# A 16-group transformer pipeline: written-out first and last turns, ones-matmuls in TensorE's queue, and first weights in three transfers

**Trace summary.** How to read it: one execution, slowest core, us unless ns; L and a number is a source line. 1 busy time by engine, 2 the same in 40 slices (tenths; PEclk the granted TensorE clock), 3 DMA queues, 4 the chain that set the end, 5 groups by cost and what they waited for, 6 DMA issues and landing times.

```text
span 1045.6 us, 18911 instructions
## 1 busy us (share of the span) xinstructions
PE 971.0 (93%) x6760; PEld 742.4 (71%) x6760; DVE 717.1 (69%) x1275; ACT 752.8 (72%) x2031; POOL 483.1 (46%) x391
## 2 busy tenths in 40 slices
...
PEclk9798999999999999999999999999999999989776
...
DMA packets 37116, 60.91 MB, mean 58 GB/s; under 512 B 10464, under 2 KB 13088, under 8 KB 36896
## 3 DMA queue, kind: packets, MB, share of 16 engines
...
HBM read 21.95 MB, written 4.19 MB: 25 GB/s over the span
## 4 chain that ended last, share of the span: by engine, by line
PE 86%; DVE 6%; ACT 3%; issue 2%; POOL 2%; DMA 1%; POOLq 0%; SPq 0%; DVEq 0%; ACTq 0%
PE psum L375 38%; PE psum L476 11%; PE psum L393 6%; PE psum L438 5%; PE psum L400 4%; PE psum L424 3%; PE psum L380 3%; PE psum L546 3%; PE psum L450 3%; DVE tmp L898 2%; PE psum L506 2%; PE psum L556 2%; PE psum L494 2%; POOL xm L972 1%; PE psum L552 1%
## 5 line engine op out<-in xcount | busy, mean ns | idle before, releaser
L989 POOL TENSOR_TENSOR rs<-st,rr 128x512 f32<-128x512 f32 x128 | 188.3, 1481 | 265.1 <-DVE st L920 253.0
L964 POOL TENSOR_TENSOR probs<-probs,rsum 128x512 f32<-128x512 f32 x128 | 146.0, 1141 | 205.6 <-DVE rsum L809 204.2
L621 ACT ACTIVATE probs<-psum,neg_max 128x128 f32<-128x128 f32 x512 | 180.7, 398 | 19.7 <-DVE neg_max L804 19.4
L593 ACT ACT_TABLE_LOAD x126 | 161.7, 1283 | 2.3
L920 DVE TENSOR_TENSOR_SCAN st<-decay,kv 128x512 f32<-128x512 f32 x128 | 156.2, 1232 | 0.2
L375 PE MATMUL psum<-xm,w_sb 128*128 128x256 f32 x512 | 125.1, 393 | 1.6 <-POOL xm L972 1.0
L621 ACT ACTIVATION_READ_ACCUMULATOR probs<-psum,neg_max 128x1 f32 x512 | 121.6, 238 | 0.0
L375 PEld LDWEIGHTS psum<-xm,w_sb 128*128 128x128 f32 x512 | 96.7, 194 | 31.8 <-issue 15.9
L375 PE MATMUL psum<-y,w_sb 128*128 128x256 f32 x512 | 117.2, 388 | 2.2 <-DVE y L837 2.2
L476 PE MATMUL psum<-hid,w_sb 128*128 128x256 f32 x512 | 113.1, 379 | 0.0
L375 PEld LDWEIGHTS psum<-y,w_sb 128*128 128x128 f32 x512 | 97.7, 193 | 19.0 <-issue 3.0
...
## 6 DMA issues: line engine op xcount, KB each, us to landing
vb<-vr SPq DMA_DIRECT2D x128, 256.0 KB, 7.4
...
```

Of the source, the lines that this page charges most:

```text
L593: sc.preload_act_table_set(table)
L621: last = fn(probs[:, u % PROBS, n, :], bank(g, f"s{u}")[:, n * P:(n + 1) * P], ACT.Exp, bias=neg_max[:, u % PROBS, n:n + 1], accum_out=sum ...
L964: tt(probs[:, u % PROBS, :, :], probs[:, u % PROBS, :, :], rsum[:, u % PROBS, :].unsqueeze(2).broadcast_to([P, 4, KEYS]), ALU.mult).then_i ...
L989: tt(rs[:, (RH * g + n) % RS, :], st[:, n % 2, :], flat(rr), ALU.mult).then_inc(rs_made.sem, 1)
```

**Old kernel.**

- Median of 3 runs: 1046.31 us (1045.92 to 1046.83)
- The profiled execution's own time: 1047.43 us
- Its span, first to last instruction: 1045.6 us
- Mean granted TensorE clock: 0.961 of 2.4 GHz

**Task.**

```python
h = concat([ctx, x], axis=1)                              # layer 0: cross attention, 16 heads of 16
q = x @ q_w + q_b;  k, v = split(h @ kv_w + kv_b)
a = softmax(where(mask, q @ k.T / 16, -inf)) @ v
y = rmsnorm(a @ out_w + out_b + x, postnorm_w)
x = gelu(y @ mlp_w1 + mlp_b1) @ mlp_w2 + mlp_b2 + x

xa = layernorm(x);  sx = shift(xa) - xa                   # layer 1: a recurrence over 64 positions
xxx = einsum(tanh((xa + sx * maa_x) @ maa_w1), maa_w2)
xk, xw, xv, xr, xg = xa + sx * (maa_stack + xxx)
w = exp(-exp(time_decay + tanh(xw @ td_w1) @ td_w2))
r, k, v, g = xr @ Wr.T, xk @ Wk.T, xv @ Wv.T, silu(xg @ Wg.T)
out_t = r_t (u * k_t v_t + s);  s = k_t v_t + w_t * s     # 32 heads of 8 x 8, state s
x1 = x + groupnorm(out) * g @ Wo.T
xc = layernorm(x1)
return x1 + sigmoid(xr2 @ Wfr.T) * (relu(xk2 @ Wfk.T)**2 @ Wfv.T)   # xk2, xr2: xc mixed with its shift
```

**Change tried.** Turns 0 to 3 and turns 15 to 20 get orders of their own on every engine (`PE_FIRST`, `PE_LAST` and so on), with the group written in each token; turns 4 to 14 keep the old orders. The same pieces run, each once, in another order. Groups 0, 1, 2, 13, 14 and 15 get banks of their own (`GROUP_BANK`). Ahead of 26 pieces (`WARM`) PE multiplies a bf16 tile of ones by itself, each time 128 x 128 by 512 columns, into the bank that the piece then overwrites: 154 such matmuls, 34 in the first turns, 2 in turn 4 and 118 in the last. They come before the piece's own waits, behind its wait for the bank. The first weights go in three transfers: q, then (behind h) k and `vec`, then (behind the mask and a row) v. ACT loads its first table at the start.

```diff
-W_PARTS = (("q", "v"), ("o", "w1"), ("maa1", "Wg"), ("Wfk", "Wfv"))
+W_PARTS = (("q", "q"), ("o", "w1"), ("maa1", "Wg"), ("Wfk", "Wfv"), ("k", "k"), ("v", "v"))
...
+GROUP_BANK = {
...
+FIRST_TURNS, LAST_TURN = 4, 15
+PE_FIRST = """0:q 0:k0 0:k1 0:sc0 0:v0 0:v1 0:tr0 0:sc1 0:bias 0:tr2 0:tr1 1:q 0:tr3 1:k0 0:tr5 0:va0 0:tr4 0:tr6 1:k1 0:tr7 0:va1 1:sc0 0:o 1:v0 0:rms 1:v1 0:w0
+0:w1 0:w2 0:c0 0:w3 0:c1 0:c2 0:c3 1:sc1 0:mean0 1:tr0 1:tr1 0:var0 1:tr2 2:k0 1:tr3 0:maa 0:xp 2:k1 0:td1 1:va0 1:tr4 0:V 1:tr6 1:tr5 0:K 0:R 1:tr7
+0:x4 1:va1 0:td2 1:o 2:q 0:G 0:coef 1:rms 2:sc0 1:w0 1:w1 1:w2 1:c0 1:c1 1:w3 1:c2 0:ga0 1:c3 2:v0 2:v1 1:mean0 0:ga1 2:tr1 0:cen 1:var0 2:tr2 3:k0
+0:gvar 2:sc1 2:tr0 1:maa 1:xp 3:k1 0:O 2:tr3 1:V 1:K 1:td1 2:va0 0:mean1 2:tr6 2:tr4 2:tr7 2:tr5 1:R 2:va1 1:x4 0:var1 1:td2 2:o 3:q 1:G 2:rms 3:sc0
+3:v0 2:w0 2:w1 2:c0 2:w2 2:w3 2:c1 2:c2 2:c3 1:ga0 2:mean0"""
...
+PE_LAST = """14:tr0 11:fk 13:var0 11:fr 14:tr1 12:coef 11:fv 12:ga1 13:maa 12:cen 13:xp 12:gvar 14:v1 13:td1 14:tr3 14:sc1 13:V 14:tr2 12:O 15:q 15:k0 13:K
+12:mean1 14:tr6 14:va0 13:td2 14:tr5 14:tr7 14:tr4 15:v0 14:va1 15:k1 14:o 13:R 13:x4 15:sc0 14:rms 12:var1 15:v1 14:w0 14:w1 14:w2 14:w3 14:c0 14:c1
+14:c2 14:c3 12:fk 15:tr1 14:mean0 13:ga0 13:G 12:fv 14:var0 15:tr2 13:coef 12:fr 13:ga1 15:tr0 14:maa 13:cen 14:xp 13:gvar 15:sc1 15:tr3 14:K 13:O
+14:V 13:mean1 15:va0 14:x4 15:tr6 15:tr4 15:tr5 15:tr7 14:td1 15:va1 13:var1 15:o 14:td2 14:G 15:rms 14:R 15:w0 15:w1 15:w2 15:c0 15:w3 15:c1 15:c2
+15:c3 15:mean0 14:ga0 15:var0 14:coef 13:fr 13:fk 15:maa 15:xp 13:fv 15:td1 15:V 15:x4 15:K 15:td2 14:ga1 15:R 14:cen 14:gvar 15:coef 15:G 14:O
+14:mean1 14:var1 15:ga0 14:fr 14:fk 15:ga1 15:cen 14:fv 15:gvar 15:O 15:mean1 15:var1 15:fk 15:fr 15:fv"""
+ACT_FIRST = """0:qt 0:row0 0:kt0 0:kt1 0:ex0 0:ex1 0:vv0 0:ex2 0:vv1 0:ex3 0:ex4 0:pt1 0:ex5 0:ex6 0:pt3 1:kt0 0:ex7 0:ev0 1:qt 0:pt5 0:pt7 1:kt1 0:first 0:ev1 1:ex1
...
+ACT_LAST = """14:ex7 15:qt 13:K 13:e1 14:ev0 14:pt7 13:decay 14:pt5 12:sq1 14:ev1 15:kt1 15:vv0 15:kt0 14:ysq 13:R 14:lna 12:lnr1 15:ex0 15:ex1 15:ex2 12:row1
...
...
+12:sx1 13:st4 12:xf0 13:st5 12:xf1 15:in1 13:kv7 14:x1 14:hm0 13:st6 14:ct0 15:in2 14:hv0 13:gate 15:in3 13:st7 14:nm0 13:bonus 15:pt2 14:sx0 14:z
+13:sum 12:fin 15:pt0 14:tm0 14:tm1 14:tm2 13:gn 15:mx4 15:mx5 13:og 14:tm3 15:in4 15:mx6 13:res 15:in5 13:hm1 15:mx7 15:in6 13:ct1 15:in7 14:tm4
+15:pt4 15:pt6 15:at0 13:hv1 15:at1 15:y 15:ysum 13:nm1 14:kv0 14:kv1 15:yn 14:kv2 14:kv3 14:st0 14:kv4 14:kv5 14:st1 14:st2 14:st3 14:st4 15:x1 15:hm0
+13:sx1 15:ct0 13:xf0 15:hv0 14:st5 13:xf1 15:nm0 14:kv6 15:sx0 15:z 14:st6 14:gate 14:kv7 15:tm0 15:tm1 15:tm2 13:fin 14:bonus 15:tm3 14:st7 15:tm4
+14:sum 14:gn 15:kv0 15:kv1 15:kv2 14:og 15:st0 15:kv3 14:res 14:hm1 15:st1 15:kv4 14:ct1 15:st2 14:hv1 15:st3 14:nm1 15:gate 15:st4 15:kv5 15:kv6
+14:sx1 15:st5 14:xf0 15:bonus 14:xf1 15:kv7 15:st6 15:st7 15:sum 14:fin 15:gn 15:og 15:res 15:hm1 15:ct1 15:hv1 15:nm1 15:sx1 15:xf0 15:xf1 15:fin"""
...
+13:rs3 15:pn0 13:rs4 15:pn1 12:act 15:pn2 13:rs5 13:rs6 13:rs7 12:fin 15:pn3 14:xm0 14:xm1 14:xm2 15:pn4 15:pn5 15:pn6 15:pn7 14:xm3 14:xm4 14:rk
+14:rs0 14:rs1 14:rs2 14:rs3 14:rs4 13:act 14:rs5 15:xm0 15:xm1 15:xm2 13:fin 14:rs6 14:rs7 15:xm3 15:xm4 15:rk 15:rs0 15:rs1 15:rs2 15:rs3 15:rs4
+15:rs5 15:rs6 15:rs7 14:act 14:fin 15:act 15:fin"""
...
+SP_FIRST = """0:h 0:loadk 0:mask 0:row0 0:loadv 0:row1 0:load0 0:s0 1:mask 0:xa 1:h 0:load1 2:h 1:row0 2:mask 1:xa 0:spread 3:mask 2:row0 1:s0 3:h 3:row0 2:xa 2:s0"""
...
+WARM = {(0, "q"): 11, (0, "sc0"): 3, (0, "va1"): 3, (0, "rms"): 2, (0, "var0"): 2, (0, "maa"): 4, (0, "xp"): 2, (1, "o"): 2, (2, "mean0"): 2, (2,
+        "var0"): 2, (15, "sc1"): 3, (13, "var1"): 2, (15, "mean0"): 6, (13, "fr"): 1, (15, "V"): 2, (14, "gvar"): 3, (14, "mean1"): 6, (14, "var1"):
+        15, (15, "ga0"): 2, (14, "fr"): 28, (15, "cen"): 3, (15, "O"): 15, (15, "mean1"): 5, (15, "var1"): 8, (15, "fk"): 19, (0, "k0"): 3}
...
+def turns(first, order, last):
+
+    pieces = tokens(order)
+    steady = [(i - lag, piece) for i in range(FIRST_TURNS, LAST_TURN) for lag, piece in pieces
+              if 0 <= i - lag < GROUPS and (piece not in ONCE or i == lag)]
+    return tokens(first) + steady + tokens(last)
 
...
-            bank = BANK[name]
+            bank = GROUP_BANK.get(g, {}).get(name, BANK[name])
...
+                elif piece == "loadk":
+                    load_weights(4)
+                    sp.dma_start(vec[:, :], VEC[:, :]).then_inc(ld_vec.sem, 16)
+                elif piece == "loadv":
+                    load_weights(5)
...
-            sp.dma_start(vec[:, :], VEC[:, :]).then_inc(ld_vec.sem, 16)
             load_weights(0)
...
+            def multiply_ones(n, to):
+
+                for _ in range(n):
+                    mm(to, ones_bf[:, :], ones_bf[:, :].unsqueeze(1).broadcast_to([P, 4, P]), start=True, stop=True)
...
+                if (g, piece) in WARM:
+                    pe.wait_ge(fills.sem, 1)
+                    multiply_ones(WARM[g, piece], opened(g, OPENS[piece][0]))
                 if piece in ("q", "k0", "k1", "v0", "v1"):
                     if g == 0:
-                        pe.wait_ge(ld_w[0].sem, 16)
+                        pe.wait_ge(ld_w[{"q": 0, "k": 4, "v": 5}[piece[0]]].sem, 16)
...
-            loaded = [None]
+            loaded = [LEARNT]
+            sc.preload_act_table_set(LEARNT)
```

More of the change, by code:

```diff
@@ new lines @@
+2:th 1:gsq 1:lng 2:tw 1:gu 3:pt3 3:ex4 2:V 3:vv1 3:ex5 3:ex6"""
+ACT_ORDER = """1:ex7 2:K 2:R 1:pt5 1:ev0 3:row1 1:pt7 2:e1 3:sq1 1:ev1 2:decay 3:lnr1 1:ysq 0:qt 0:kt1 0:kt0 1:lna 0:vv0 3:sh1 0:ex0 0:ex1 1:ge0 1:ge1 1:ge2 1:ge3
+0:ex2 0:ex3 2:G 1:sq0 1:lnr0 3:relu 1:sh0 3:tr 1:first 1:th 0:pt1 2:gsq 2:lng 0:row0 1:tw 0:vv1 2:gu 0:ex4 1:V 0:pt3 0:ex5 0:ex6"""
+ACT_LAST = """14:ex7 15:qt 13:K 13:e1 14:ev0 14:pt7 13:decay 14:pt5 12:sq1 14:ev1 15:kt1 15:vv0 15:kt0 14:ysq 13:R 14:lna 12:lnr1 15:ex0 15:ex1 15:ex2 12:row1
@@ new lines @@
+DVE_FIRST = """0:mask 0:mx0 0:mx1 0:mx2 0:in0 0:in1 0:pt0 0:mx3 0:in2 0:mx4 1:mask 0:pt2 0:in3 0:mx5 0:in4 0:mx6 0:in5 0:mx7 0:in6 0:fold0 0:in7 0:pt6 0:pt4 0:at0
+0:at1 1:mx0 1:mx1 1:mx2 0:y 1:mx3 0:ysum 0:yn 1:in0 0:fold1 0:fold2 1:in1 1:in2 0:x1 1:in3 0:hm0 1:mx4 0:ct0 1:mx5 0:hv0 0:nm0 1:in4 1:pt2 1:pt0 0:sx0
+0:z 1:mx6 1:in5 0:tm0 0:tm1 1:mx7 0:tm2 1:at0 1:in6 1:in7 1:pt4 0:tm3 1:pt6 2:mask 0:tm4 1:at1 1:y 0:kv0 0:kv1 0:st0 1:ysum 0:st1 1:yn 2:mx0 0:kv2
+0:kv3 0:kv4 0:st2 2:in0 0:kv5 2:mx1 2:mx2 0:kv6 0:st3 0:st4 0:kv7 2:in1 0:st5 2:mx3 0:st6 1:x1 0:gate 0:st7 1:hm0 0:bonus 2:in2 1:ct0 0:sum 1:hv0
@@ L71 @@
+2:pt2 1:nm0 2:in3 1:sx0 1:z 2:pt0 0:gn 2:mx4 2:mx5 1:tm0 0:og 1:tm1 2:mx6 1:tm2 1:tm3 2:in4 0:res 2:mx7 2:in5 0:hm1 2:in6 2:in7 3:mask 2:pt6 0:ct1
+2:pt4 2:at0 0:hv1 1:tm4 2:at1 1:kv0 1:st0 2:y 1:kv1"""
 DVE_ORDER = """2:ysum 4:nm1 3:kv2 3:st1 2:yn 3:st2 1:mx0 1:mx1 3:kv3 4:sx1 3:kv4 4:xf0 4:xf1 3:st3 3:st4 3:kv5 1:mx2 1:mx3 3:st5 3:kv6 2:fold1 3:kv7 1:in0 2:fold2
```

44 lines of the change are left out of this document (28 added, 16 removed), and 21 rows, old and new, of the table GROUP_BANK.

**After the run.** Run time went down by 2.4%.

The changed kernel takes 1020.53 us in the median of 4 runs (1020.27 to 1023.07), against 1046.57 us (1045.92 to 1048.27) before: a ratio of 0.9757 [0.9743, 0.9771], 26.0 us less. I had predicted 1008 us, with a range of 992 to 1027. The profiled execution's own time is 1023.07 us, so it stands 2.5 us above the median. Its span is 1021.2 us, 24.4 less than before's.

The account below looks back on a forecast made before the run. PE's work was taken to bound the middle, leaving 103 us of slack at the two ends. Gains of 25.5 us in the first part and 12.2 in the last, 37.7 in all, gave 1008 us from 1046.3, range 992 to 1027.

Parts of the forecast that it names:

- The first part: Start of the kernel up to turn 4: turn 4 at 165 us instead of 190.6, a gain of 25.5 us.
- the table load of 1.28 us: ACT's loads before its first Identity and in the chain behind the last `ga1`: each 1.28 us, counted as saved.
- The split of the transfer: First weights: 512 KB less ahead of h saves 1.2 us, `vec` some 0.4; `q` starts at 5.7 us.
- A one: One warming matmul on PE: 0.22 to 0.43 us, taken as 0.22, fitting into waits at full clock.
- The last part: From turn 15 to the end: 195.3 us instead of 207.5, 12.2 us won.
- end of `c3`: MLP of group 15: group 14's `td2`, `G` and `R` fill waits, so `c3` at 110.5 us instead of 114.7.
- from there to the first `kv`: From group 15's `c3` to its first `kv`: 27 us instead of 32, 5 us won.
- first `kv` to the last `ga1`: Group 15's scans: 27.5 us taken; 29.9 if `kv` waits for a running `rs` as before, 22.9 without blocking.
- `ga1` to the end: Final chain: 30.3 us instead of 35.2, as half pace and a table load, 4.9 us, go.
- seven instructions that lengthen that of 15: DVE among group 15's scans: 14's `og`, `res`, `hm1`, `ct1`, `hv1` and 15's `gate`, `bonus` add 4.2 us.
- the last part gives nothing: Rival, chance 0.16: the seven instructions, each met by an `rs`, cost up to 7 us more; 12 us eaten, 1020 us.
- clock did not stay low in the first softmax: Rival, chance 0.08, claimed the clock stays low there: some 10 us of half pace remain, 1018 us.

Follow-up runs that it names:

- sixth experiment: The changed kernel without the table load at ACT's start: 1022.46 us, ratio 0.9771.
- first two experiments: The changed kernel with the last turns put back to old orders, banks and no ones, 1025.18 us; then with the first turns put back instead, 1039.5 us.
- eighth experiment: The changed kernel with group 15's `K` copy ahead of 14's `gsq`, three `kv` ahead of `gn`, `st0` ahead of `og`, `G` ahead of `coef`: 1020.46 us.
- second: The changed kernel with turns 0 to 3 back to old orders, banks and no ones; three transfers and early table load stay: 1039.5 us, ratio 0.9925.
- fifth: The changed kernel with `vec` first and q, k and v in one transfer ahead of h again: 1025.11 us, ratio 0.98.
- ninth experiments: The eighth experiment's kernel without group 15's eight spread transfers of V, its `kv` using group 14's V: 1020.07 us, ratio 0.9744.
- twelfth: The eighth experiment's kernel with DVE's first two scans of group 15 right behind `kv0` and `kv1`: 1020.63 us, ratio 0.9761.
- third experiment: The changed kernel with all 154 ones taken out; orders, banks and transfers as changed: 1029.62 us, ratio 0.9844.
- seventh experiment: The changed kernel with POOL's `rs` of group 15 done on 64 of its 512 columns: 1019.14 us, ratio 0.975.
- tenth: The eighth experiment's kernel with three more ones ahead of group 1's `xp` and group 2's `tr3` ahead of group 3's `k1`: 1026.53 us, ratio 0.9803.

**Why the prediction came out as it did.**

**The first part was right.** `q` at 5.82 (5.7 predicted), full pace for `q` and `k0`, the scores at 12.79 (12) and 18.39 (17.5), `w0` at 40.97 (41), turn 4 at 167.39 (165): 23.2 us for 25.5. Other traces with the same first turns start turn 4 at 165.7 to 166.7; the changed kernel's had `k1` and `O` near 123 us below full pace. One term of it was wrong without harm: the table load of 1.28 us was hidden by `kt`. The split of the transfer was worth more than its 1.6 us of landing: without it PE idled 2.46 us between the ones and `q`, and `q` lost its full pace too. One bound was added up wrong, without weight: with all the slack left and 10 us won at the start the gain would be 12 us (190.6 less 46.1, 113 and 19.5), not 11.

**A one** costs 0.22 us at full pace: 15 of them take 3.40 us in the tail. The first eleven, from a standing start, take 4.19, or 0.38 each. That they fill waits was right, but only with orders whose waits lie where the ones hang: with the old orders they win nothing.

**The last part failed**, as a size: 2.2 us for 12.2 in the changed kernel's trace, 3.4 in the sixth experiment's, whose last turns are the same, and some 4 to 5 by the medians of the first two experiments. Term by term, from turn 15:

| | predicted | measured | sixth experiment | before |
|---|---|---|---|---|
| end of `c3` | 110.5 | 113.4 | 113.4 | 114.7 |
| from there to the first `kv` | 27 | 31.1 | 31.1 | 32.0 |
| first `kv` to the last `ga1` | 27.5 | 29.0 | 27.8 | 25.7 |
| `ga1` to the end | 30.3 | 31.8 | 31.8 | 35.2 |

*`c3`.* The waits were filled, as I said: PE's idle time before `c3` fell from 5.85 us to 2.58 (the first lines of the two fences of stretches), and the 2.5 us at half pace went. But PE's busy time up to there, at full pace, rose from 106.3 us (108.85 less 2.5) to 110.7. `G` of group 14 (1.99 us) and five ones (1.4), which stood behind `c3` or nowhere before, are now ahead of it; `td2` and `R` stood ahead of it before too, and only moved into the waits. That is some 3.4 of the 4.4 us; the rest isn't traced to a piece. 3.3 + 2.5 - 4.4 is the 1.4 measured. Filling a wait with later work doesn't bring `c3` forward. It pays only if PE binds later, and it doesn't: in the next stretch DVE and ACT do.

*The first `kv`.* The chain through `V` was right: its products are done 19.7 us behind `c3` (19 predicted), and with `K`'s copy taken out of `gsq`'s shadow the first `kv` ran 5.8 us earlier in the eighth experiment, some 25 behind `c3`, inside my 25 to 27. I saw that `gn` stood ahead of it and priced it at nothing beyond the 27. It cost 4 us. But this is not what holds the end. Two experiments moved the first product or scan by 5 to 6 us; `ga1` moved by 1.8 at most (0.5 against the sixth experiment's trace) and by nothing.

*What holds the last `ga1`.* It is group 14's chain. `O` of 14 sets `res`, and from `res` to the end of the last scan DVE works without a gap, 20.34 of 20.38 us in the changed kernel; POOL's last `rs` makes up the 2.3 us from there to `ga1`:

```profile
966.68:987.06 20.38, 16.36 (x76) 7.84 (x75) 20.34 (x23) 5.78 (x8) 8.56 (x6) 1.00 0.08 10
```

From `res` to `ga1` it is 22.7 us in the changed kernel and in the second, fifth, eighth and ninth experiments, 22.9 in the sixth and 22.2 in the twelfth (964.71 to 986.94), wherever the first scan stood, while `res` itself comes anywhere from 143.6 to 147.6 us behind `coef`. It shrinks when DVE's work shrinks: 21.5 us with less of 14's work, and 19.2 with `rs` narrow (966.37 to 985.58). In that stretch stand seven of 15's scans, four of its `kv`, its `gate` and `bonus`, and 14's `hm1`, `ct1`, `hv1`, `nm1`, `sx1` and `xf`, with 15's last `kv` and two scans behind `xf1`. My "seven instructions that lengthen that of 15" were the right suspects. I had 29.9 us for this stretch with full blocking and took 27.5; 27.8 came where 15's `coef` and `G` ran at full pace, 29.0 where they did not, which makes `O` and `res` late. What I had not seen is that the order lets group 14 fall back. Its `ga1` comes 136.4 us behind turn 15 now (952.31), and came at 122.7 before, by this row of PE's timeline of the kernel before:

```profile
960.77 1.07 PE L546 MATMUL psum<-rs,heads 128*32 128x512 f32 x8
```

So its `O` and norm lie among 15's scans, and 15's scans wait in one queue with them. Which move of the order costs group 14 these 13.7 us was not traced.

*The end* took 31.8 for 30.3, at full clock throughout. The ones there hold the clock (0.78 before, 1.00 now; without them `O` takes 3.78 us and `fk` with `fr` 5.91 in the third experiment), and the three terms of half pace came: `O` 1.99 instead of 3.38, `fk` and `fr` 3.72 instead of 5.25, the variance 0.70 instead of 1.22. The term that failed is the table load of 1.28 us. It stands in the new end too, and ACT's root behind it waits for PE's `gvar`:

```profile
993.12 1.28 ACT L684 ACT_TABLE_LOAD   x1
995.09 0.69 ACT L672 ACTIVATE og<-psum,vec 128x512 f32<-128x512 f32 x1 [0.69 <-PE psum L649]
```

Before, the load of 1014.92 ran beside `gvar` as well, so taking it away could have won 0.1 us:

```profile
1014.96 1.12 PE L559 MATMUL psum<-og,same 128*128 128x512 f32 x2 [0.75 <-ACT og L727]
```

**The rival that came** is "the last part gives nothing", 1020 us, by its own mechanism only in part; that its number is met within 1 us is luck. I had each of seven instructions met by an `rs`, up to 7 us more between the first `kv` and `ga1`. The seventh experiment shows the blocking as a price of 3 us, and the stretch is at most 1.5 us over my sum. The Trainium skill, SBUF — State Buffer, "SBUF: two separate sides", says that a DVE instruction with two SBUF inputs and a GpSimd one that reads SBUF exclude each other, and the `og` of 1.74 us beside 0.69 agrees. The rest of the 10 us lies in the other three terms: the work ahead of `c3`, group 14's norm ahead of the first `kv`, and the table load. The rival said that group 14's end would be late; that its chain then sets group 15's, no rival had. The clock did not stay low in the first softmax: projections there take 1.89 us (22.00 in the changed kernel), and also in the kernel without ones (23.73), so that the fill raised it isn't shown. The row from 40 to 44 us of the kernel before has transposes only up to 41.1 us, then `bias` and `va0`, so it bore less on transposes than I said.

**What stays open.** The same last turns end 199.3 to 202.2 us behind `coef` in four traces, and their paces at 15's `coef` and `G` differ. Why PE takes up one pace or the other there, behind the same wait, the traces don't show. In the seventh to the twelfth experiment (without the tenth) `ga1` stands 0.5 to 2.0 us ahead of the 167.5 of full pace, while the medians lie within 1.4 us of the changed kernel's, inside the intervals, so whether these edits win anything the runs can't say. No version was found that beats the changed kernel beyond doubt. Moving 15's last three scans ahead of 14's `xf` was not tried, nor fewer than 28 ones ahead of `fr` together with less work on DVE.
